# A two-layer transformer kernel on eight cores: GpSimd splits the expert weights in 12 pieces tied to attention heads instead of in two long passes

## The edit

The two large splits (gate and up weights, 128x4096; down weights, 128x2048) leave the common list. They become 12 pieces of 128x512, each a copy to float16 (`tensor_scalar`) and a subtraction (`tensor_tensor`). Piece n waits for its own part of the weights and for `prob_ready` to reach `BEFORE_PIECE[n]`. VectorE raises `prob_ready` by one at the end of each `normalise`, so that 12 means "unit 5, j = 1 is normalised". Pieces 0 and 1 stand between the jobs of the feed-forward layer, 2 to 7 after them, 8 to 11 after the layer norm. Clearing (`at1.clear`), and with it the rotation behind it, waits for `prob_ready` of 27 (unit 13, j = 0). The loads get a semaphore for each part. The user of the weights waits for all 12 pieces.

```diff
             norm0.normalise(pool, 1)
-            w.split(pool, w.LAYER1, w.LARGE)
+            w.split(pool, w.LAYER1, len(w.rest))
             beside.gpsimd(pool)
-            w.split(pool, w.LARGE, len(w.rest))
+            w.split_pieces(pool, 2, 8)
             c.norm1.newton(pool, 0)
             c.norm1.normalise(pool, 0)
+            w.split_pieces(pool, 8, 12)
+            pool.wait_ge(at0.prob_ready, 27)
             at1.clear(pool)
             at1.gpsimd_first(pool)
...
-            ("moe", "moe", 64, self.moe[:, :, :, :], [a[:, :, :, :] for a in c.moe]),
-            ("moe_down", "moe_down", 32, self.moe_down[:, :, :, :], [a[:, :, :, :] for a in c.moe_down])]
...
+        pairs = [slice(e, e + 2) for e in range(0, E, 2)]
+        self.pieces = ([(f"moe{e // 2}", self.moe[:, e, :, :], [a[:, e, :, :] for a in c.moe])
+                        for e in range(E)] +
+                       [(f"moe_down{n // 2}", self.moe_down[:, two, :, :], [a[:, two, :, :] for a in c.moe_down])
+                        for n, two in enumerate(pairs)])
...
+    BEFORE_PIECE = (12, 14, 16, 17, 18, 19, 20, 21, 23, 24, 25, 26)
...
+    def split_pieces(self, pool, first, end):
+        for n in range(first, end):
+            needs, src, (hi, lo) = self.pieces[n]
+            pool.wait_ge(self.loaded[needs], 16)
+            pool.wait_ge(self.c.attention0.prob_ready, self.BEFORE_PIECE[n])
+            pool.tensor_scalar(hi, src, 1.0, 1.0, ALU.mult, ALU.mult).then_inc(self.piece_hi, 1)
+            pool.wait_ge(self.piece_hi, n + 1)
+            pool.tensor_tensor(lo, src, hi, ALU.subtract).then_inc(self.piece_split, 1)
...
             pool.tensor_tensor(lo, c.product[k][:, :], hi, ALU.subtract).then_inc(self.lo_done, 1)
+            if k < 2:
+                c.weights.split_pieces(pool, k, k + 1)
...
-        self.c.weights.wait_split(pe, "moe_down")
+        self.c.weights.wait_pieces(pe)
```

More of the change, by code:

```diff
@@ L344, in __init__ @@
         self.x_loaded = [sem(f"x_loaded{b}") for b in range(BATCH)]
-        self.loaded = {n: sem(f"{n}_loaded") for n in ("qk0", "qk1", "v", "w", "ffn", "layer1", "moe", "moe_down",
+        self.loaded = {n: sem(f"{n}_loaded") for n in ("qk0", "qk1", "v", "w", "ffn", "layer1", "moe0", "moe1",
+                                                       "moe2", "moe3", "moe_down0", "moe_down1",
                                                        "constants")}
@@ L349, in __init__ @@
         self.pool_hi, self.pool_scaled, self.split_done = sem("pool_hi"), sem("pool_scaled"), sem("split_done")
+        self.piece_hi, self.piece_split = sem("piece_hi"), sem("piece_split")
         self.ident_ready = sem("ident_ready")
@@ L363, in __init__, with wait_pieces @@
             ("wqv", "layer1", 32, self.wqv[:, :, :], [a[:, :, :] for a in c.wqv]),
-            ("router", "layer1", 32, self.router[:, :], [a[:, :] for a in c.router]),
-            ("moe", "moe", 64, self.moe[:, :, :, :], [a[:, :, :, :] for a in c.moe]),
-            ("moe_down", "moe_down", 32, self.moe_down[:, :, :, :], [a[:, :, :, :] for a in c.moe_down])]
-    LAYER1, LARGE = 7, 9
+            ("router", "layer1", 32, self.router[:, :], [a[:, :] for a in c.router])]
+        pairs = [slice(e, e + 2) for e in range(0, E, 2)]
[3 more added lines that the diff above has]
+                        for n, two in enumerate(pairs)])
+    LAYER1 = 7
+    BEFORE_PIECE = (12, 14, 16, 17, 18, 19, 20, 21, 23, 24, 25, 26)
+    def wait_pieces(self, eng):
+        eng.wait_ge(self.piece_split, len(self.pieces))
+    def split_pieces(self, pool, first, end):
[6 more added lines that the diff above has]
+            pool.tensor_tensor(lo, src, hi, ALU.subtract).then_inc(self.piece_split, 1)
     def wait_split(self, eng, name):
@@ L400, in load_later @@
             at = slice((step - 2) * E // 4, (step - 1) * E // 4)
-            sp.dma_start(self.moe[:, at, :, :], dram["moe"][:, at, :, :]).then_inc(loaded["moe"], 16)
+            sp.dma_start(self.moe[:, at, :, :], dram["moe"][:, at, :, :]).then_inc(
+                loaded[f"moe{step - 2}"], 16)
         elif step < 8:
             at = slice((step - 6) * E // 2, (step - 5) * E // 2)
-            sp.dma_start(self.moe_down[:, at, :, :], dram["moe_down"][:, at, :, :]).then_inc(loaded["moe_down"], 16)
+            sp.dma_start(self.moe_down[:, at, :, :], dram["moe_down"][:, at, :, :]).then_inc(
+                loaded[f"moe_down{step - 6}"], 16)
         elif step < 8 + GH:
```

## The computation

```python
x = L0_attn_x                                   # 16 x 512 x 128, float32
xn = layernorm(x)
x = x + attention0(xn) + ffn0(xn)               # 16 causal heads of 64; gated FFN, hidden 384
xn = layernorm(x)
x = x + attention1(xn) + ffn1(xn)               # 16 heads of 8, rotary; mixture of 8 experts
...
logits = x @ router_w.T                         # ffn1: two experts chosen for each token
for e in range(E):                              # E = 8, hidden 256
    h = silu(x @ w_gate[e].T) * (x @ w_up[e].T)
    out = out + dense_w[:, e:e + 1] * (h @ w_down[e].T)
```

## The kernel as it stood

| | before |
|---|---|
| time, median of 3 runs | 424.1 us (422.87 to 425.94) |
| profiled execution, slowest core's span | 422.8 us |
| spans of the 8 cores in it | 414.2 to 422.8 us |
| PE busy | 374.7 us, 89% |
| DVE busy | 321.6 us, 76% |
| ACT busy | 279.4 us, 66% |
| POOL busy | 140.5 us, 33% |
| chain that ended last | PE 67%, DVE 23%, ACT 5%, issue 3%, DMA 2% |

### One profiled run, no edit

How to read it: one execution, slowest core, us unless ns; L and a number is a source line. 1 busy time by engine, 2 the same in 40 slices (tenths; PEclk the granted TensorE clock), 3 DMA queues, 4 the chain that set the end, 5 groups by cost and what they waited for, 6 DMA issues and landing times.

```text
span 422.8 us, 8408 instructions; the slowest of 8 cores (414.2 to 422.8 us)
## 1 busy us (share of the span) xinstructions
PE 374.7 (89%) x2978; PEld 216.8 (51%) x2978; DVE 321.6 (76%) x735; ACT 279.4 (66%) x637; POOL 140.5 (33%) x163
## 2 busy tenths in 40 slices
PE   5479999999908999997988789899999989999995
PEld 4325667666605776575664433333333324766664
DVE  1876888888898888988758988999777822666665
ACT  1035889999806788776984657567677676555662
POOL 3770300122594006354008144701000001556552
PEclk9575999999967999998999989999999999999999
DMA  7304455553502434331300000000000000000000
GB/s 182 122 2 89 103 139 142 129 129 91 127 11 52 102 88 101 74 77 37 76 3 0 2 0 2 2 1 0 2 2 0 0 2 2 1 2 2 27 2 25
DMA packets 14920, 20.56 MB, mean 49 GB/s; under 512 B 2720, under 2 KB 9120, under 8 KB 14880
## 3 DMA queue, kind: packets, MB, share of 16 engines
q1 hardware_dynamic: 14592, 18.99, 18.5%
q10 hardware_dynamic: 288, 1.05, 1.1%
HBM read 7.71 MB, written 0.52 MB: 19 GB/s over the span
## 4 chain that ended last, share of the span: by engine, by line
PE 67%; DVE 23%; ACT 5%; issue 3%; DMA 2%; ACTq 0%; DVEq 0%
PE psum L987 11%; PE psum L705 7%; PE psum L723 7%; DVE at_prob L902 6%; PE psum L735 6%; PE psum L1539 6%; DVE at_neg_max L1727 6%; PE psum L1513 5%; PE psum L998 5%; PE psum L1526 4%; PE psum L669 4%; PE psum L683 2%; ACT at_prob L811 2%; DMA x<-in_L_attn_x 2%; PE psum L748 2%
## 5 line engine op out<-in xcount | busy, mean ns | idle before, releaser
L1727 DVE TENSOR_REDUCE at_neg_max<-psum 128x1 f32<-128x512 f32 x128 | 83.5, 684 | 17.0 <-PE psum L1513 16.9
L811 ACT ACTIVATE at_prob<-psum,at_neg_max 128x512 f32<-128x512 f32 (+3 forms) x128 | 65.8, 526 | 39.4 <-DVE at_neg_max L892 39.4
L1678 ACT ACTIVATE at_probT<-psum 128x1024 f32<-128x1024 f32 x64 | 62.7, 1022 | 29.6 <-PE psum L1526 29.3
L892 DVE TENSOR_REDUCE at_neg_max<-psum 128x1 f32<-128x512 f32 (+3 forms) x128 | 54.0, 481 | 9.7 <-PE psum L707 9.6
L902 DVE TENSOR_SCALAR at_prob<-at_prob,at_inv_total 128x128 f32<-128x128 f32 (+3 forms) x128 | 59.8, 543 | 1.1
L723 PE MATMUL psum<-ident,at_prob 128*128 128x128 f32 x320 | 43.6, 285 | 12.6 <-DVE at_prob L902 12.4
L1513 PE MATMUL psum<-keys,qT 128*128 128x512 f16 x128 | 47.4, 389 | 8.2 <-DVE at_neg_max L1727 7.3
L705 PE MATMUL psum<-at_key,at_query 128*128 128x128 f16 (+7 forms) x256 | 48.4, 310 | 2.8 <-DVE at_key L878 2.8
L1054 POOL TENSOR_TENSOR hidden_lo<-product,hidden_hi 128x512 f16<-128x512 f32 x33 | 37.6, 1158 | 39.5 <-ACT hidden_hi L1043 39.2
L822 ACT ACTIVATE at_probT<-psum 128x512 f32<-128x512 f32 (+3 forms) x128 | 45.9, 463 | 0.2
L723 PEld LDWEIGHTS psum<-ident,at_prob 128*128 128x128 f32 x320 | 36.2, 146 | 16.0 <-DVE at_prob L902 13.3
(11 more groups left out here) (240 smaller groups left out, 802.6 us busy)
## 6 DMA issues: line engine op xcount, KB each, us to landing
at_key<-at_halves SPq DMA_DIRECT2D x60, 128.0 KB, 2.4
at_query<-at_halves SPq DMA_DIRECT2D x60, 64.0 KB, 2.0
loaded_moe<-in_moe SPq DMA_DIRECT2D x4, 512.0 KB, 4.4
loaded_qk<-in_qk ACTq DMA_DIRECT2D x2, 512.0 KB, 8.2
loaded_moe_down<-in_moe_down SPq DMA_DIRECT2D x2, 512.0 KB, 4.2
keys<-in_keys SPq DMA_DIRECT2D x4, 256.0 KB, 3.3
x<-in_L_attn_x SPq DMA_DIRECT2D x2, 256.0 KB, 9.2
loaded_v<-in_v SPq DMA_DIRECT2D x1, 512.0 KB, 11.4
```

Of the source, the lines that this page charges most:

```text
L811: op = act.activation(self.prob[j][i][:, :], self.place[i], ACT.Exp, bias=self.neg_max[j][:, i:i + 1], accum_out=self.total[j][:, i:i + 1])
L892: op = dve.tensor_reduce(self.neg_max[j][:, i:i + 1], self.place[i], AX_X, ALU.max, negate=True)
L1678: act.activation(self.probT[group % 2][:, s, 2 * half:2 * half + 2, :].rearrange("p k t -> p (k t)"), self.s_bank[half], ACT.Exp, scale=RO ...
L1727: dve.tensor_reduce(self.neg_max[group % 2][:, t, s:s + 1], self.max_bank[n % 2], AX_X, ALU.max, negate=True).then_inc(self.max_done, 1)
```

## On the chip

The kernel now needs 3.0% less time.

| | before | changed |
|---|---|---|
| time, median of 4 runs | 424.76 us (422.87 to 425.94) | 411.43 us (409.27 to 412.77) |
| ratio | | 0.9703, 95% interval 0.9636 to 0.9769 |
| profiled span, slowest core | 422.8 us | 407.1 us |
| profiled span, median of 8 cores | 416.85 us | 405.75 us |
| PE busy | 374.7 us | 371.4 us, 91% |

A forecast was written before the change was run, and what follows sets the result against it. TensorE was taken to set the pace of layer 0's attention, except where GpSimd's long instructions held up a normalisation. The terms 12.8 + 1.5 - 2 = 12.3 us gave some 412 us; predicted 411.5 us, range 408 to 416 us.

The forecast's parts named there:

- 12.8 us off the held-up normalisation: Units 7 and 8: one head's normalisation, 14.06 us under GpSimd's long instructions, returns to 1.27 us, taking 12.8 us off the path.
- 1.5 us from the clearing: As clearing moves too, a normalisation of 2.79 us returns to 1.27 us, saving 1.5 us.
- Pieces cost nothing where they stand: A piece of about 0.62 + 1.16 us behind a normalisation should end before the next, over 4 us away.
- keeps the 3.6 us: The rotation slowed the normalisation of 187.18 us from 1.27 to 4.90 us; put off, it meets another, so 3.6 us stay.
- 1 to 3 us are added by putting it off: Behind the late clearing, the copy of the strips may meet one more normalisation: 1 to 3 us added, 2 in the sum.
- The late rotation does not stall TensorE: TensorE wants the rotated queries only in unit 14, which still holds after the rotation is put off.
- the sum was 12.3: Total gain forecast for the kernel: 12.8 + 1.5 - 2 = 12.3 us, some 412 us.

## Looking back

### Why the prediction was right

Forecast were 411.5 us, range 408 to 416; measured 411.43 us. The change cuts GpSimd's two long passes over the expert weights into 12 pieces, and starts each piece behind the normalisation of an attention head.

The main cause, stated outright: VectorE's multiplications from SBUF to SBUF, which normalise the attention probabilities, wait until GpSimd's running instruction is over. Under long GpSimd instructions they get in one at a time, where one of these ends and the next begins. These are the four multiplications of the normalisation that took 14.06 us in the kernel before, and what GpSimd ran:

```profile
114.04 0.32 DVE L902 TENSOR_SCALAR at_prob<-at_prob,at_inv_total 128x128 f32<-128x128 f32 x1
114.28 3.71 DVE L902 TENSOR_SCALAR at_prob<-at_prob,at_inv_total 128x256 f32<-128x256 f32 x1
117.91 8.16 DVE L902 TENSOR_SCALAR at_prob<-at_prob,at_inv_total 128x384 f32<-128x384 f32 x1
125.99 2.11 DVE L902 TENSOR_SCALAR at_prob<-at_prob,at_inv_total 128x512 f32<-128x512 f32 x1
...
114.24 3.60 POOL L449 TENSOR_SCALAR moe_hi<-loaded_moe 128x4096 f16<-128x4096 f32 x1
117.93 7.92 POOL L451 TENSOR_TENSOR moe_lo<-loaded_moe,moe_hi 128x4096 f16<-128x4096 f32 x1
125.82 2.00 POOL L449 TENSOR_SCALAR moe_down_hi<-loaded_moe_down 128x2048 f16<-128x2048 f32 x1
```

The last three multiplications end at 117.99, 126.07 and 128.10 us, each 0.15 to 0.28 us behind the end of a GpSimd instruction (117.84, 125.85 and 127.82 us). Meanwhile TensorE, which had nothing else to do, stood idle for 11.07 us. Cut in pieces and each piece started just behind a normalisation, the same work disturbs none. The attention runs in 16 units of two heads each; the stretch that holds this, from unit 7 to unit 9, fell from 35.57 to 21.84 us, and TensorE is busy through all of it.

Both halves of the change are needed for the whole gain. With the pieces but no waits for heads the kernel took 416.21 us and the stretch 26.40 us: four normalisations of 2.66 to 3.30 us. With the long passes and one wait for a head, it took 418.44 us and the stretch 31.50 us. So 9.2 us come with the length of an instruction alone and 4.1 us with the place alone; together they give 13.7 us.

Point by point:

- 12.8 us off the held-up normalisation: right, and slightly low. The stretch gave 13.7 us. Two things were not in the term: the next normalisation had also taken 1.92 us, and TensorE came back from its 11 us of idleness at the lower of its two clocks (granted clock 0.50 from 128.16 to 130.56 us). After that pause, ten transpositions took 2.40 us, as a row of before shows; in the changed kernel ten such take 1.31 us. The two come to 0.65 and 1.1 us, more than the 0.9 us that was missing, so part of what was counted had been hidden in other waits.

```profile
128.16 2.40 PE L723 MATMUL psum<-ident,at_prob 128*128 128x128 f32 x10 [11.07 <-DVE at_prob L902]
```

- 1.5 us from the clearing, which no longer holds up the second normalisation of unit 11: right, 1.4 us (16.89 to 15.50).
- Pieces cost nothing where they stand: right. Normalisations between them take 1.27 to 1.32 us.
- The rotation of the next attention's queries keeps the 3.6 us by which it slows a normalisation, and 1 to 3 us are added by putting it off, with 2 in the sum: the direction was right, the size was too small. The put-off rotation and copy of the strips meet two normalisations, of 3.75 and 4.84 us, 6.05 us over 2 x 1.27 where one had been 3.6 us over; that adds 2.4 us in them alone. The stretch grew by 3.5 us (29.73 to 33.25). Part of the rest is probably clock again, though no run separates it. Before, this stretch ran on four cores at a granted clock of 1.00 in 29.4 us and on four at 0.94 in 30.1 to 30.3 us; in the changed kernel no core had 1.00, four had 0.95 (32.8 to 33.2 us) and four 0.90 (33.3 to 33.6 us). Core 0 before, and core 0 of the changed kernel:

```profile
183.09:212.49 29.40, 24.55 (x222) 16.65 (x220) 23.83 (x53) 22.81 (x72) 8.36 (x6) 1.00 0.26 55
...
166.19:199.81 33.62, 27.36 (x222) 18.88 (x220) 26.25 (x53) 23.03 (x72) 15.22 (x13) 0.90 0.22 48
```

On the slowest core of the changed kernel TensorE had been idle for 2.74 us before the matrix products of 191.36 us, and soon after, with clearing and rotation long over, the clock is down:

```profile
187.00:196.00 9.00, 5.95 (x52) 4.71 (x53) 6.23 (x16) 6.55 (x18) 0.00 (x0) 0.81 0.20 44
```

- The late rotation does not stall TensorE: right. The rotation ended at 182.9 us, TensorE turned the queries at 192.0 us, right behind its products of 191.36 us, and those had waited for VectorE's `at_yT_lo` and not for the rotation.

The two misses have opposite signs, 0.9 us and 1.5 us, and nearly cancel. Part of the agreement to 0.1 us is luck: a time is that of the slowest core, whose span moves by some us with things that the change doesn't touch: from unit 0 to unit 5 alone, three of the sixteen in the two profiles took 58.5 to 58.8 us, and most of the others 55.6. The eight cores' median span gained 11.1 us in the profiled executions and the median time 13.3 us (424.76 to 411.43), where the sum was 12.3.

For the wait itself, the Trainium skill says in "SBUF — State Buffer", section "Who interferes with whom": VectorE and GpSimd share a port pair, a `tensor_scalar` of VectorE in a 2-port mode can contend for it, whoever issues first keeps it for the whole instruction and the other "fully blocks". The trace agrees on the length of the wait: with a 7.92 us subtraction running, one of the four multiplications took 8.16 us, the largest of that line. That these multiplications ran in such a mode is inferred from their waiting, and which of the two issued first is not settled by the trace: the multiplication is recorded from 117.91 us, the subtraction from 117.93 us. The same section says that on trn2 `tensor_reduce` never contends; here the row maxima, which also read PSUM and not SBUF, took 1.67 us for four both under GpSimd's pieces and without them.

### What to carry to other kernels

An engine that is 33% busy and has no place in the chain of work can still be the one that stops it. Look for an instruction of VectorE that is many times longer than its median, and see what GpSimd runs at that moment. Then keep each GpSimd instruction shorter than the free time between two such instructions of VectorE, and start it right behind one; cutting alone leaves a smaller price at every meeting. When work is put off, follow what stands behind it in the same queue: here the rotation met two heads instead of one, and its 3.5 us ate a quarter of the 13.7 us won.

### What the runs showed of the hardware

- Where GpSimd's instructions stand back to back, a multiplication gets in where one ends. Four multiplications sat out two or three GpSimd instructions, so a meeting cost about the sum of those: 14.06 us (3.60, 7.92 and 2.00), 10.61 us (8.05 and 2.00), and 2.66 to 3.30 us with pieces of 0.62 and 1.16 us.
- Clearing, which reads nothing, holds VectorE up as well. The normalisation that it met took 2.79 us, and 1.27 us where clearing was gone. Its first multiplication, beside one clearing instruction of 1.80 us:

```profile
170.29 1.90 DVE L902 TENSOR_SCALAR at_prob<-at_prob,at_inv_total 128x128 f32<-128x128 f32 x1
170.32 1.80 POOL L1812 MEMSET val<- 128x2048 f32 x1
```

- In the other direction GpSimd pays little: pieces that met multiplications, in the kernel without waits, took up to 0.73 and 1.26 us instead of 0.62 and 1.16. Nor does GpSimd get in at every boundary: in the changed kernel an instruction of the layer norm began at 149.46 us beside a normalisation of 149.13 us and took 1.14 us, where its median is 0.79, while the normalisation took 1.32 us.
- The granted clock followed TensorE's idleness: 0.81 over the stretch with 11 us of idleness in one go, 1.00 over the stretch of the pieces without waits, where 3.5 us (26.41 - 22.93) lay idle in several parts.
- Cores that run the same instructions differ with the granted clock. From unit 0 to unit 5, where the kernels are alike, the slow cores of the two profiles took 58.5 to 58.8 us at 0.93 or 0.94, and the others mostly 55.6 us at 1.00. From unit 13 to unit 15, in the kernel before and in the two that keep its clearing and have only the pieces or only one wait, cores at 1.00 took 29.4 us and cores at 0.94 took 30.1 to 30.9 us. With the clearing put back in the changed kernel, though, two cores at 0.94 took 29.5 and 29.6 us, as the others did at 1.00. Why the clock fell on these cores and not on the others is open.
